# Multiplying the identity by itself on TensorE during its long waits, in a fused transformer layer on eight cores

### What does this kernel compute?

```python
x = x + attn_a(layernorm(x))   # 32 query heads of 8, 8 key heads, rope, causal
x = x + ffn(layernorm(x))      # silu(gate) * up, 256 -> 2 x 1024 -> 256
x = x + attn_b(layernorm(x))   # 16 heads of 16, biases, causal
x = x + ffn(layernorm(x))      # the same weights
```

### What was edited?

At certain places TensorE gets `ident x ident` multiplications (128 x 128, float32) into a PSUM bank that is overwritten later, ahead of a wait. None of their results is read. There are 17 in the front, 14 spread over four of the eight tiles of `qkv_a`, 25 in the first group of the first attention, 10 in the head of each feed-forward, and 10 in the second attention. In `scores_T` and `transpose_max` of the first attention, the order of two waits is exchanged, so that the multiplications come between them.

```diff
+LONE = {4: 2, 5: 2, 6: 5, 7: 5}
...
+            def keep_busy(bank, n):
+                for _ in range(n):
+                    nc.tensor.matmul(PS[:, bank, 0:P], ident[:, :], ident[:, :], start=True, stop=True)
+
...
+                keep_busy(7, 7)
                 transpose_tile(q, 0)
+                keep_busy(7, 10)
                 pe.wait_ge(s_in.wa, 16)
                 project(0)
                 transpose_tile(q, 1)
...
                     if t + 2 < TILES:
                         project(t + 2)
+                    keep_busy(7, LONE.get(t, 0))
                     transpose_parts(q, t)
...
                 def scores_T(g, step, half):
...
-                    if j == 0 and half == 0:
-
-                        wait(pe, s.m_loaded, 16 * (CHUNKS * g + c + 1))
...
                     wait(pe, s.exp_done, 2 * STEPS * g + 2 * step + half - 1)
+                    if j == 0 and half == 0:
+                        if g == 0:
+                            keep_busy(0, 6 if c == 0 else 3)
+                        wait(pe, s.m_loaded, 16 * (CHUNKS * g + c + 1))
...
                 def transpose_max(g, c):
+                    bank = turn("M", g, c)
+                    if g == 0:
+                        keep_busy(bank, 8)
                     wait(pe, s.neg_ready, CHUNKS * g + c + 1)
-                    bank = turn("M", g, c)
...
                 def transpose_x(c):
                     wait(pe, f.x_low, KC * c)
+                    if c == 0:
+                        keep_busy(0, 8)
...
                                 if m == 0 and half == 0:
+                                    if c == 0 and k == 0:
+                                        keep_busy(2, 2)
                                     wait(pe, f.x_low, KC * c + k + 1)
...
                 def transpose_max(g):
+                    if g == 0:
+                        keep_busy(BANKS_B["M", 0, g][0], 7)
                     pe.wait_ge(s.neg_ready, 2 * (g + 1))
...
                     if n == 0:
+                        if g == 0:
+                            keep_busy(0, 3)
                         pe.wait_ge(s.q_max, g + 1)
```

### What does the profiler show before the change?

One profiled execution on the slowest core, in us unless ns is written; L12 is line 12 of the kernel. 1 busy time (PEld: TensorE's weight loads), 2 busy tenths in 40 slices (PEclk: granted clock), 3 DMA queues, 4 the chain that ended last, 5 costly groups with the idle time before them and its releaser, 6 DMA issues.

```text
span 498.6 us, 8705 instructions; the slowest of 8 cores (495.3 to 498.6 us)
## 1 busy us (share of the span) xinstructions
PE 439.5 (88%) x3015; PEld 244.1 (49%) x3040; DVE 344.5 (69%) x1042; ACT 264.2 (53%) x417; POOL 90.6 (18%) x126
## 2 busy tenths in 40 slices
PE   1766779999999999999999898989989996898697
PEld 0433323333333333333333246769877874555487
DVE  4676868999999999999897025463362579576433
ACT  3572314466765766776676774440555324366432
POOL 9342120041332414142231211200000000000000
PEclk9996778999999999999999999999999999799979
DMA  4015200103041120202000000000000000000000
GB/s 121 1 48 162 61 24 0 42 24 104 5 122 28 45 84 22 63 3 81 5 2 1 2 1 3 0 1 0 1 0 2 1 1 0 1 2 1 3 0 22
DMA packets 14603, 13.57 MB, mean 27 GB/s; under 512 B 3936, under 2 KB 13152, under 8 KB 14560
## 3 DMA queue, kind: packets, MB, share of 16 engines
q1 hardware_dynamic: 13520, 12.95, 8.9%
q10 hardware_dynamic: 1040, 0.07, 0.1%
HBM read 10.46 MB, written 2.36 MB: 26 GB/s over the span
## 4 chain that ended last, share of the span: by engine, by line
PE 62%; DVE 22%; issue 7%; ACT 5%; DMA 2%; SPq 0%; POOL 0%; DVEq 0%; ACTq 0%
PE PS L1524 17%; PE PS L1430 12%; PE PS L1395 9%; DVE mx L1024 9%; PE PS L1414 9%; DVE masked L1018 2%; PE PS L1438 2%; PE PS L1597 2%; PE PS L1687 1%; DMA x<-in_x 1%; DVE neg_m L1043 1%; PE PS L1627 1%; PE PS L1673 1%; ACT work L758 1%; DVE mx_b L1195 1%
## 5 line engine op out<-in xcount | busy, mean ns | idle before, releaser
L758 ACT ACTIVATE work<-PS 128x1024 f32<-128x1024 f32 (+1 forms) x192 | 146.9, 811 | 85.5 <-PE PS L1414 84.4
L1024 DVE TENSOR_REDUCE mx<-PS 128x1 f32<-128x512 f32 (+3 forms) x172 | 107.7, 671 | 17.9 <-PE PS L1398 9.4
L1395 PE MATMUL PS<-KT,QT 96*128 96x512 bf16 (+3 forms) x384 | 112.0, 344 | 4.7 <-DVE mx L1024 3.9
L1414 PE MATMUL PS<-QT,KT 128*128 128x512 bf16 (+3 forms) x359 | 87.1, 328 | 5.3 <-DMA QT<-mT 2.0
L1018 DVE CUSTOM_DVE_ANT_0 masked<-PS,mask_wide 128x128 bf16<-128x128 f32 (+3 forms) x192 | 85.4, 485 | 6.9 <-PE PS L1395 5.6
L1430 PE MATMUL PS<-work,V 128*32 128x512 f32 (+3 forms) x768 | 82.9, 505 | 0.7 <-POOL work L634 0.3
L634 POOL TENSOR_SCALAR_AFFINE_SELECT work<-work 128x512 f32<-128x512 f32 x64 | 40.8, 638 | 198.2 <-ACT work L758 198.2
L1395 PEld LDWEIGHTS PS<-KT,QT 96*128 96x128 bf16 x384 | 33.6, 100 | 84.0 <-DVE mx L1024 34.2
L1414 PEld LDWEIGHTS PS<-QT,KT 128*128 128x128 bf16 x384 | 34.8, 99 | 30.0 <-ACT work L758 7.0
L1118 DVE TENSOR_TENSOR h_sb<-gate_sb,PS 128x512 f32<-128x512 f32 (+1 forms) x24 | 14.3, 597 | 34.8 <-ACT gate_sb L789 34.8
L789 ACT ACTIVATE gate_sb<-PS 128x512 f32<-128x512 f32 (+1 forms) x24 | 12.6, 527 | 46.9 <-PE PS L1524 46.9
(11 more groups left out here) (158 smaller groups left out, 632.9 us busy)
## 6 DMA issues: line engine op xcount, KB each, us to landing
w_piece<-in_w_gate_up SPq DMA_DIRECT2D x8, 256.0 KB, 2.5
QT<-scratch_a SPq DMA_DIRECT2D x16, 96.0 KB
scratch_a<-attn_mem SPq DMA_DIRECT2D x2, 640.0 KB, 4.1
QT<-scratch_a SPq DMA_DIRECT2D x16, 64.0 KB
w_piece<-in_w_down SPq DMA_DIRECT2D x4, 256.0 KB, 2.7
w_qkv_b<-in_w_qkv_b SPq DMA_DIRECT2D x1, 768.0 KB, 6.0
x<-in_x SPq DMA_DIRECT2D x1, 512.0 KB, 8.0
scratch_a<-attn_mem SPq DMA_DIRECT2D x2, 256.0 KB, 2.3
```

What stands on the lines that cost most here:

```text
L758: nc.scalar.activation(PT[:, step % 3, 2 * half:2 * half + 2, off:NT], PS[:, 2 * half:2 * half + 2, off:NT], ACT.Exp, scale=SCALE_A).then_ ...
L1024: nc.vector.tensor_reduce(mx[:, c + half if c else 0, i % CHUNK, heads[0]:heads[-1] + 1], PS[:, bank, 0:len(heads) * w].rearrange("p (h k) ...
L1395: last = nc.tensor.matmul(dst, QT[0:MAX_ROW, g % 3, i // CHUNK, h, i % CHUNK * P:(i % CHUNK + 1) * P], KT[0:MAX_ROW, g, k0:k0 + w], start= ...
L1414: last = nc.tensor.matmul(PS[:, h, off:NT], KT[:, g, j * P:(j + 1) * P], QT[:, g % 3, c, h, off:NT], start=True, stop=True)
```

### How fast was the old version?

| what | value |
|---|---|
| time, median of 3 runs | 500.79 us (500.06 to 504.18) |
| the profiled execution: its time, span of its slowest core | 500.32 us, 498.6 us |
| spans of all cores | 495.3 to 498.6 us |
| mean granted TensorE clock of the cores | 0.962 to 0.969 |
| busy share of TensorE, VectorE, ScalarE, GpSimd | 88%, 69%, 53%, 18% |
| chain that ended last: TensorE, VectorE, issue, ScalarE, DMA | 62%, 22%, 7%, 5%, 2% |

### Faster or slower?

The kernel now needs 0.86% less time.

The changed kernel took 497.76 us (median of 12 runs) where the kernel before took 503.27 us (12 runs). Some executions fall into a slower state, and every ratio in this text compares fast executions alone: here it is 0.9914 (95% interval 0.9891 to 0.9936), where the two medians stand at 0.989. That is faster by 0.86%, or 4.3 us of 500.

A forecast was written before the change was run, and what follows sets the result against it. TensorE's low clock level (1.2 GHz) was taken to bound the kernel in its slow stretches. Gains of 1.0, 3, 1.7 and 2.5 us less 1.5 net 6.7, taken as 6 below 500.8: 494.8 us, between 491.0 and 499.0.

The forecast's parts named there:

- only 0.7 us off its sum of 6.7: Whole kernel: some of the net 6.7 us will be lost where the clock still falls between two waits, so 6 was taken.
- The front: Front of the kernel: a clock that stays up brings 1.0 us, of the 1.3 us in the first projections.
- the first group of the first attention: At 70 to 80 us: brings 3 us, since half speed costs up to that; VectorE's maxima take some back.
- The head of the first feed-forward: Transposes right behind other work, no long wait: eight multiplications ahead of them cost about 1.5 us.
- The second attention: Slow stretch of the second attention: brings 1.7 us, of at most 2, if the clock then stays up.
- The second feed-forward: Slow stretch of the second feed-forward: brings 2.5 us, half of it, where TensorE alone is the limit.
- The strongest way to the other side: Clock falls anyway; multiplications outlast four waits by about 1 us, cost 3 at feed-forward 1: near 506; slower by over 1%, 0.04.

### Why was the prediction right in time and wrong in one step?

- **The measured outcome and its cause.** The kernel became 0.86% faster because TensorE's clock stayed up where it used to fall: in the front, in the first group of the first attention and in the second feed-forward. The granted clock from 35 to 80 us was 0.73 to 0.81 in the eight cores before and 0.96 to 1.00 after. On the mean of eight cores of one execution the last transposes of the first attention came 4.0 us earlier (301.9 to 297.9) and the second feed-forward got 2.0 us shorter (20.3 to 18.2); with the multiplications up to the first attention alone the kernel took 0.9959 of before, with those of the second feed-forward alone 0.9938. More than half of this 6 us was given back: 1.5 us at the head of the first feed-forward, and 2.4 us in the last stretch of the second attention, where the clock now fell in most cores. The prediction took only 0.7 us off its sum of 6.7 for such falls; its range held, but its odds, 0.60 for a gain of over 1%, did not point to this outcome.
- **The front (predicted to bring 1.0 us) and the first group of the first attention (3 us).** The front was under-sized and the first group over-sized: the stage up to the last transposes of the parts gave 1.7 us (it also holds the 14 multiplications on four tiles, which had no term of their own), the rest of the first attention 2.3. That they add up to the 4.0 that was foreseen is luck. The first projection went from 2.90 to 1.53 us, and the clock at 70 to 80 us from 0.66 in the slowest core of before to 1.00 in all eight; then VectorE, busy 9.5 of these 10 us, set the pace, and its maxima make up 60% of core 1's chain of waits there (before 25%). Part of the first group's gain went into new waits. The chain of waits of core 1 after shows it:

```profile
44.14 2.31 DMA KT<-scratch_a
...
46.50 0.40 PE PS L1405
...
48.06 1.34 PE PS L1317 x12
49.40 0.43 PE PS L1425 x2
```

  The chain now runs through the load of the keys and through six of the added multiplications themselves (12 records, 1.34 us) ahead of the first transposed scores. TensorE waited 0.3 to 2.1 us for such loads in each of the eight cores, before 0 to 0.6. From the transposes of the first maxima to these scores it is 3.7 us on the mean, before 3.0.
- **The head of the first feed-forward (predicted to cost 1.5 us, since there is no long wait to fill).** It cost 1.5 us: 4.0 us from the last transpose of the attention to the first product, before 2.5. Without the ten multiplications there the head took 2.5 us again, the granted clock stayed at 1.00, and the kernel took 0.9886 of before.
- **The second attention (predicted to bring 1.7 us): the step that failed.** From its first maxima to the head of the second feed-forward it went from 51.7 to 53.7 us on the mean, a loss of about 1.9. The step took it that the ten multiplications win 1.7 us in the slow stretch behind these maxima, and that a clock kept up there stays up. The first was over-sized: the stretch from these maxima to the first weighing of the values went from 12.6 to 12.0 us, as the clock still fell in it in three cores, and to only 11.7 us in a kernel with eight more multiplications further behind, whose clock was 1.00 throughout. Three of the ten come after the wait that they were to fill. TensorE of core 4 in the changed kernel:

```profile
421.07 0.94 PE L1317 MATMUL PS<-ident_own 128*128 128x128 f32 x6 [1.20 <-DVE Q_B L1223]
421.93 0.49 PE L1694 MATMUL PS<-Q_B,K_B 64*128 64x256 f32 x4
```

  The 1.20 us of idle time lie ahead of them, the scores behind them, 0.86 us late. By an estimate from these figures the stretch would have given 0.9 + 0.86, about 1.8 us, without this delay; no run moved the three. The second assumption was plainly wrong. Behind the first weighing the clock fell in six of eight cores, one of which had already fallen behind the maxima. Core 4 of the changed kernel, which kept its clock there, then core 1:

```profile
458.00:465.00 7.00, 5.14 (x88) 3.45 (x88) 2.63 (x11) 4.71 (x8) 0.00 (x0) 1.00 0.00 0
```

```profile
458.00:465.00 7.00, 6.85 (x70) 4.13 (x68) 1.98 (x8) 3.06 (x6) 0.00 (x0) 0.51 0.00 0
```

  Core 1 gets 70 of the instructions done in which core 4 gets 88, and is busy for longer. From the first weighing to the head of the second feed-forward the two cores that kept the clock took 38.9 us, the six others 41.0 to 43.3. Eight more multiplications in the waits of 0.4 to 0.7 us of these last groups kept it at 1.00 in all eight cores, each of which took 39.6 us, and the kernel took 0.9880 of before (0.9823 to 0.9937): the cause of this loss, too little work in these waits, is shown by the clock and this stretch; the interval of the time overlaps the changed kernel's.
- **The second feed-forward (predicted 2.5 us).** It brought 2.0 us on the mean. The term was read from one core, the slowest of before, and for that core it was near: from the last transposes of the head to the last product it took 20.6 us, after 18.2. Some cores had lost less (19.2 us in core 1).
- **The strongest way to the other side (multiplications at the low clock that outlast their waits, and a kernel slower than before)** happened once, in core 1 of the profiled execution: the seven ahead of the second attention's first maxima took 3.36 us where other cores needed 1.83, and the transposes of the maxima came 1.2 us later than in core 4. By the first weighing nothing of this was left: it came at 431.7 us, and at 431.9 in core 4, whose clock fell in between.
- **The time is the slowest core's.** From 20 runs of the kernel before to 11 of the changed one the mean core span fell by 3.0 us (497.2 to 494.2) and the slowest by 3.6 (499.8 to 496.2). A clock that falls in some cores and not in others moves the time by what the unluckiest core loses. With the multiplications up to the first attention alone, this attention ended 5.0 us earlier on the mean, six cores ended at 489.9 to 493.6 us, two whose clock fell again early in the last group ended at 496.9 and 498.1, and the time was only 2 us better.
- **What stays open.** Where the clock stayed up behind the second attention's first maxima and the last groups got nothing, it fell in the last stretch: in all eight cores of the kernel without the first feed-forward's ten, and in all five such cores of the changed one. Where it fell behind the first maxima, it mostly stayed up later: at 0.99 or more up to the head of the second feed-forward in seven of eight cores of before, in seven of eight with the second feed-forward's ten alone, in six of eight without the second attention's ten, and in four of eight with the multiplications up to the first attention alone. Why one fall often spares the next was not tried. Nor do the times show what the second attention's ten are worth: without them the kernel took 0.9943 of before (0.9895 to 0.9992), with the mean core span at 492.3 us and not 494.2, and the slowest core where it was (496.4 and 496.2). The exchanged order of two waits in the first attention was not run by itself; both waits have to end in either order.
- The Trainium skill, page "TensorE: Matmul & The Clock Gate", section "What's actually happening", says that the throttled state is the default and that activity releases it. The trace agrees: the first projections took 2.90 us after a long wait in the kernel before, and 1.53 us after filler work in the changed one.
- The Trainium skill, the same page and section, also says that the monitor behind the clock runs freely and does not start anew with a kernel, so that the moment of a change differs from run to run. Two cores of the changed kernel are in line with that, without proving it: at 457.83 and 458.05 us they did the same work after the same wait of 0.74 us, and only the first fell; their clocks had also fallen at different times before (417.2 and 422.4 us).

### What carries over to other kernels?

Filler work on TensorE pays where a real wait stands ahead of work that TensorE bounds; read for each place what lies between the filler and the next real instruction, since filler behind the wait, or ahead of work that was ready (0.9 and 1.5 us here), is plain cost. Keeping the clock up in one wait does not keep it up in the next: look at the granted clock of all cores over the whole span after each step, and fill the short waits that follow as well (a net 2 us in the stretch here). Where the time is that of the slowest core, judge by the worst core.

### What did the runs show of the hardware?

- The granted clock of the profile's stretches can be blind at the start: in the first 12 us of the kernel before it reads 1.00, while the first projections, from 11.07 us on, took almost twice as long (2.90 us against 1.53 after). The first record of the clock in the trace stands at 13.1 to 15.8 us in the eight cores before, and at 5.6 to 7.6 us in the changed kernel; ahead of it the profile has none.
- The clock fell with no long wait ahead of it. In the last groups of the second attention no wait was longer than 0.74 us, and the granted clock of six cores was 0.50 to 0.76 at 458 to 470 us; with eight multiplications in these waits all eight cores kept 1.00.
- Cores that do the same work differ in whether they fall: before, the spans of eight cores spread over 3.3 us (495.3 to 498.6), with the multiplications up to the first attention alone over 8.2 us (489.9 to 498.1), and with eight more than in the changed kernel over 3.1 us (489.3 to 492.4).
